# Cross-attention with 64-row score products and 32-column value products, and products between address loads

## The diff under test

The scores of a tile come from two products, each over 64 rows of the queries (8 heads) and 256 columns, into two banks. Of the odd tiles VectorE reads the scores straight from PSUM, finds the largest and subtracts it itself; even tiles go by ScalarE and GpSimd as before. The values (and, apart, a mask of ones that sums the denominators) are the stationary operand, in blocks of 32 columns, and the exponentials stream past them; the result is transposed already, so that the transposes and copies of the output go. The bias of the second feed-forward layer is scaled by ScalarE and added by GpSimd, no longer by VectorE. In front of the experts, two dummy products go and three come after each of the three address loads. The diff leaves out the declaration of the constants' widths and of the semaphores.

```diff
@@ -26,7 +26,8 @@
 H, DH = 16, 8
 HC = P // M
 NC = H // HC
-VW = HC * DH + HC
+VW = HC * DH
+HH = H // 2
 FF0 = 2 * D
 E, HID = 8, 512
 EC = HID // P
@@ -126,7 +127,8 @@
         kT, kbd, vx = sb("kT", [P, B * M]), sb("kbd", [P, B, H, M]), sb("vx", [P, B, NC, VW])
         qT, mx = sb("qT", [P, B * N]), sb("mx", [P, 2, H])
         sd, ex, exT = sb("sd", [P, 2, H, M]), sb("ex", [P, 2, H * M]), sb("exT", [P, 2, H * M])
-        rd, oN, oT = sb("rd", [P, 2, NC, HC]), sb("oN", [P, T, D]), sb("oT", [P, B * N])
+        rd, oN, oT = sb("rd", [P, 2, P]), sb("oN", [P, T, D]), sb("oT", [P, B * N])
+        gb2 = sb("gb2", [P, D])
         h1T = sb("h1T", [P, B, 2, N])
         scores = h1T[:, 0].rearrange("p c (h m) -> p c h m", m=M)
         junk, asum = sb("junk", [P, 2 * HID]), sb("asum", [P, 7])
@@ -204,7 +206,16 @@
         hd, hr, hq4 = (sb(n, [P, 2, I4]) for n in ("hd", "hr", "hq4"))
         hqT = sb("hqT", [P, 2, IC, P])
 
-        bank = [ctx.enter_context(nc.psum_tensor(f"bank{i}", [P, 512], F32)) for i in range(8)]
+        banks = ctx.enter_context(nc.psum_tensor("bank", [P, 8, 512], F32))
+        bank = [banks[:, i] for i in range(8)]
+
+        def score_banks(t):
+
+            k = 2 * (t % 2)
+            return banks[:, k:k + 2, 0:HH * M].rearrange("p r (h m) -> p r h m", m=M)
+
+        def both_rows(ap):
+            return ap.rearrange("p (r h) m -> p r h m", r=2)
 
         block_scales = bank[6][:, 0:4 * 4 * HB].rearrange("p (n q k) -> p n q k", n=4, q=4)
         ham, hsl, hup, hinv = (block_scales[:, n] for n in range(4))
@@ -297,12 +308,14 @@
             for b in range(B):
                 rstd(0, b)
 
-            for i in range(T):
-                k = i % 2
-                pool.wait_ge(s["max_ready"], i + 1)
+            for i in range(0, T, 2):
+                pool.wait_ge(s["max_ready"], i // 2 + 1)
                 if i >= 2:
                     pool.wait_ge(s["exp_ready"], i - 1)
-                nc.gpsimd.tensor_tensor(sd[:, k], scores[:, k], spread(mx[:, k, :], M), ALU.subtract).then_inc(s["s_shifted"], 1)
+                nc.gpsimd.tensor_tensor(sd[:, 0], scores[:, i // 2 % 2], spread(mx[:, 0, :], M), ALU.subtract).then_inc(s["s_shifted"], 1)
+            pool.wait_ge(s["b2_scaled"], 1)
+            pool.wait_ge(d_x[1], 16)
+            nc.gpsimd.tensor_tensor(xs[:], xs[:], gb2[:].unsqueeze(1).broadcast_to([P, T, D]), ALU.add).then_inc(s["b2_ready"], 1)
             for b in range(B):
                 rstd(1, b)
 
@@ -392,28 +405,30 @@
 
             def normalised(b):
                 act.wait_ge(s["xnT_psum"], b + 1)
-                evac(half(xnT, b), bank[2 + b][:]).then_inc(s["xnT_ready"], 1)
+                evac(half(xnT, b), bank[(2, 7)[b]][:]).then_inc(s["xnT_ready"], 1)
 
             def queries(b):
                 act.wait_ge(s["q_psum"], b + 1)
-                nc.scalar.activation(half(qT, b), bank[4 + b][:], ACT.Identity, bias=A("bq")).then_inc(s["q_ready"], 1)
+                nc.scalar.activation(half(qT, b), bank[(4, 6)[b]][:], ACT.Identity, bias=A("bq")).then_inc(s["q_ready"], 1)
 
             normalised(0)
             queries(0)
             for i in range(T + 2):
-                if i < T:
-                    k = i % 2
+                if i < T and i % 2 == 0:
                     act.wait_ge(s["s_psum"], i + 1)
-                    if i >= 2:
-                        act.wait_ge(s["s_shifted"], i - 1)
-                    evac(scores[:, k].rearrange("p h m -> p (h m)"), bank[k][:]).then_inc(s["s_copied"], 1)
+                    if i >= 4:
+                        act.wait_ge(s["s_shifted"], i // 2 - 1)
+                    evac(both_rows(scores[:, i // 2 % 2]), score_banks(i)).then_inc(s["s_copied"], 1)
                 if i == 1:
                     normalised(1)
                 if i == 2:
                     queries(1)
+                if i == 4:
+                    act.wait_ge(d_a2, 16)
+                    nc.scalar.activation(gb2[:], A("b2"), ACT.Copy, scale=tg[:, GX0:GX0 + 1]).then_inc(s["b2_scaled"], 1)
                 if 1 <= i <= T:
                     t = i - 1
-                    act.wait_ge(s["s_shifted"], t + 1)
+                    act.wait_ge(s[("s_shifted", "s_direct")[t % 2]], t // 2 + 1)
                     if t >= 2:
                         act.wait_ge(s["exT_psum"], t - 1)
                     nc.scalar.activation(ex[:, t % 2, :], sd[:, t % 2].rearrange("p h m -> p (h m)"), ACT.Exp,
@@ -423,10 +438,7 @@
                     act.wait_ge(s["exT_psum"], t + 1)
                     if t >= 2:
                         act.wait_ge(s["o_psum"], t - 1)
-                    evac(exT[:, t % 2, :], bank[2 + t % 2][:]).then_inc(s["exT_ready"], 1)
-            for b in range(B):
-                act.wait_ge(s["oT_psum"], HT * (b + 1))
-                evac(half(oT, b), bank[6 + b][:]).then_inc(s["oT_ready"], 1)
+                    evac(exT[:, t % 2, :], bank[4 + t % 2][:]).then_inc(s["exT_ready"], 1)
             for b in range(B):
                 for c in range(2):
                     act.wait_ge(s["ff_hidden_psum"], 2 * b + c + 1)
@@ -670,7 +682,7 @@
             nc.tensor.matmul(bank[0][:, 0:B * M], A("Wk", DC), A("ctxT", DC), start=True, stop=True).then_inc(s["kv_psum"], 1)
             def queries(b):
                 pe.wait_ge(s["xnT_ready"], b + 1)
-                nc.tensor.matmul(bank[4 + b][:], A("Wq"), half(xnT, b), start=True, stop=True).then_inc(s["q_psum"], 1)
+                nc.tensor.matmul(bank[(4, 6)[b]][:], A("Wq"), half(xnT, b), start=True, stop=True).then_inc(s["q_psum"], 1)
 
             start_clock(6)
             transpose_half(0, 2, 0)
@@ -680,23 +692,26 @@
             mm.then_inc(s["kv_psum"], 1)
             queries(0)
             start_clock(4)
-            for i in range(T + 4):
-                if i == 2:
-                    transpose_half(0, 2, 1)
-                if i == 1:
-                    pe.wait_ge(s["kv_ready"], 1)
+            for i in range(T + 3):
                 if i < T:
                     pe.wait_ge(s["q_ready"], i // HT + 1)
                     pe.wait_ge(s["kbd_ready"], i // HT + 1)
+                    if i == 0:
+                        pe.wait_ge(s["kv_ready"], 1)
                     if i >= 2:
-                        pe.wait_ge(s["s_copied"], i - 1)
-                    nc.tensor.matmul(bank[i % 2][:], tok(qT, i), kbd[:, i // HT].rearrange("p h m -> p (h m)"),
-                                     start=True, stop=True).then_inc(s["s_psum"], 1)
+                        pe.wait_ge(s[("s_copied", "s_direct")[i % 2]], i // 2)
+                    for r in range(2):
+                        rows = slice(r * P // 2, (r + 1) * P // 2)
+                        mm = nc.tensor.matmul(bank[2 * (i % 2) + r][:, 0:HH * M], tok(qT, i)[rows],
+                                              kbd[rows, i // HT, 0:HH, :].rearrange("p h m -> p (h m)"), start=True, stop=True)
+                    mm.then_inc(s["s_psum"], 1)
+                if i == 1:
+                    transpose_half(0, 6, 1)
                 if i == 2:
                     queries(1)
                 if i == T + 1:
                     pe.wait_ge(d_h, 16)
-                    pe.wait_ge(s["s_copied"], T)
+                    pe.wait_ge(s["s_copied"], T // 2)
                     keep_clock(2, 0)
                 if 2 <= i <= T + 1:
                     t = i - 2
@@ -704,33 +719,30 @@
                     if t >= 2:
                         pe.wait_ge(s["exT_ready"], t - 1)
                     for c in range(NC):
-                        mm = nc.tensor.transpose(bank[2 + t % 2][:, c * P:(c + 1) * P], tok(ex[:, t % 2], c), ident)
+                        mm = nc.tensor.transpose(bank[4 + t % 2][:, c * P:(c + 1) * P], tok(ex[:, t % 2], c), ident)
                     mm.then_inc(s["exT_psum"], 1)
-                if 3 <= i <= T + 2:
+                if i >= 3:
                     t = i - 3
                     pe.wait_ge(s["exT_ready"], t + 1)
                     if t < 2:
                         pe.wait_ge(s["q_ready"], B)
                     else:
                         pe.wait_ge(s["o_ready"], t - 1)
-                    for c in range(NC):
-                        mm = nc.tensor.matmul(bank[4 + t % 2][:, c * VW:(c + 1) * VW], tok(exT[:, t % 2], c), vx[:, t // HT, c, :],
-                                              start=True, stop=True)
+                    for n in range(2):
+                        for c in range(NC):
+                            values = vx[:, t // HT, c, :] if n == 0 else C("vmask")
+                            mm = nc.tensor.matmul(bank[6 + t % 2][c * VW:(c + 1) * VW, n * P:(n + 1) * P], values, tok(exT[:, t % 2], c),
+                                                  start=True, stop=True)
                     mm.then_inc(s["o_psum"], 1)
-                if i == T + 3:
-                    keep_clock(3, 0)
-                if i >= 4:
-                    t = i - 4
```

(60 more changed lines are left out.)

## What the kernel has to compute

```python
def _L0_xattn_ref(x, y, Wq, bq, Wk, bk, Wv, bv, W1, b1, W2, b2):
    q = (x @ Wq + bq).reshape(B, N, NUM_HEADS, HEAD_DIM)
    k = (y @ Wk + bk).reshape(B, M, NUM_HEADS, HEAD_DIM)
    v = (y @ Wv + bv).reshape(B, M, NUM_HEADS, HEAD_DIM)
    scores = jnp.einsum('bnhd,bmhd->bhnm', q, k) * scale
    attn = jax.nn.softmax(scores, axis=-1)
    out = jnp.einsum('bhnm,bmhd->bnhd', attn, v).reshape(B, N, IMAGE_DIM)
    h = jax.nn.relu(out @ W1 + b1)
    return h @ W2 + b2
...
x = x + jnp.tanh(g_xattn[0]) * _L0_xattn_ref(_layernorm(x, axis=-1), ctx_768, ...)
x = x + jnp.tanh(g_ffn[0]) * _L0_ffn_ref(_layernorm(x, axis=-1), ...)
```

## The kernel as it stood

| what | value |
|---|---|
| median of 3 runs | 188.87 us (188.35 to 190.47) |
| profiled execution, its own time | 188.24 us |
| its span in the trace | 186.4 us |
| TensorE busy | 158.1 us (85%) |
| VectorE busy | 121.9 us (65%) |
| ScalarE busy | 95.4 us (51%) |
| GpSimd busy | 75.9 us (41%) |
| score copy by ScalarE in the loop, one | 0.60 us |
| exponential by ScalarE, one | 0.62 us |
| largest score by VectorE, one | 0.69 us |
| subtraction by GpSimd, one | 1.05 us |
| first score product of the loop starts | 14.13 us |
| first feed-forward product starts | 37.80 us |
| address loads on TensorE's queue, one | 0.31 us |
| first expert product starts | 72.08 us |

### One profiled run, no edit

The page is one execution under the profiler, slowest core; times in us unless marked ns, Lnnn a source line. Parts: engine busy times, 40 slices in busy tenths (PEclk is TensorE's granted clock), DMA queues, the critical chain, the costliest instruction groups (busy, mean ns, idle before and its releaser), DMA issues.

```text
span 186.4 us, 3018 instructions
## 1 busy us (share of the span) xinstructions
PE 158.1 (85%) x937; PEld 108.2 (58%) x937; DVE 121.9 (65%) x408; ACT 95.4 (51%) x233; POOL 75.9 (41%) x77
## 2 busy tenths in 40 slices
PE   4799999999739886989999765889978775988994
PEld 3454578758527626989999332556323522656663
DVE  0682475436974749973423649575498998899992
ACT  2023967468502524856655029331259745858752
POOL 4222564002207767947656424000000046697770
PEclk9966999999985567999999999999999999999999
DMA  5999998000000126001110130000000000000011
GB/s 172 396 250 170 370 325 241 4 0 4 0 0 28 57 75 170 0 16 42 47 42 32 42 113 2 0 4 2 0 0 0 4 0 0 0 0 2 28 32 56
DMA packets 10831, 12.69 MB, mean 68 GB/s; under 512 B 720, under 2 KB 7888, under 8 KB 10688
## 3 DMA queue, kind: packets, MB, share of 16 engines
q1 hardware_dynamic: 9792, 10.49, 20.1%
q0 software_dynamic: 736, 1.51, 2.5%
q10 hardware_dynamic: 288, 0.50, 0.8%
HBM read 9.47 MB, written 3.03 MB: 67 GB/s over the span
## 4 chain that ended last, share of the span: by engine, by line
PE 53%; DVE 22%; DMA 8%; issue 7%; POOL 5%; ACT 4%; POOLq 0%; DVEq 0%
PE bank L831 8%; PE bank L840 7%; PE bank L655 5%; PE bank L693 5%; PE bank L717 4%; DVE st L1057 3%; POOL slots_in L313 3%; DMA xs<-in_x 2%; DVE hmax L1405 2%; PE bank L707 2%; PE bank L982 2%; PE bank L735 2%; PE bank L673 2%; PE bank L998 2%; PE bank L983 2%
## 5 line engine op out<-in xcount | busy, mean ns | idle before, releaser
L655 PE MATMUL bank<-ph 128*128 128x512 f16 x146 | 37.9, 393 | 4.4 <-ACT wdT L384 1.3
L294 POOL TENSOR_TENSOR rs<-ve,mhalf 128x4 f32<-128x4 f32 x8 | 8.3, 1034 | 56.5 <-DVE ve L1064 56.4
L655 PEld LDWEIGHTS bank<-ph 128*128 128x128 f16 x146 | 13.9, 102 | 20.0 <-issue 3.4
L491 ACT ACTIVATE hT<-bank,tb 128x128 f32<-128x128 f32 x58 | 16.6, 368 | 11.3 <-PE bank L831 11.3
L330 POOL DMA_INDIRECT y_tokens<-xg,tok_of x15 | 15.8, 1050 | 10.2 <-DVE xg L1266 5.6
L840 PE MATMUL bank<-w,hT 128*128 x120 | 16.0, 277 | 0.7 <-ACT hT L491 0.7
L840 PEld LDWEIGHTS bank<-w,hT 128*128 128x128 f32 x120 | 14.6, 192 | 1.1 <-issue 1.1
L305 POOL TENSOR_TENSOR sd<-h1T,mx 128x512 f32<-128x512 f32 x8 | 9.4, 1169 | 11.6 <-DVE mx L1112 11.6
L313 POOL DMA_INDIRECT slots_in<-h1T,idx x8 | 8.0, 1000 | 9.9 <-DVE idx L1194 7.8
L1112 DVE TENSOR_REDUCE mx<-h1T 128x16 f32<-128x512 f32 x8 | 5.5, 685 | 9.4 <-ACT h1T L384 9.4
L1057 DVE BATCH_NORM_STATS2 st<-xs 128x6 f32<-128x128 f32 x32 | 7.2, 282 | 5.4 <-DMA xs<-in_x 5.2
(11 more groups left out here) (270 smaller groups left out, 369.9 us busy)
## 6 DMA issues: line engine op xcount, KB each, us to landing
w<-in_moe_w SPq DMA_DIRECT2D x1, 2048.0 KB, 14.8
pl<-in_pk_l SPq DMA_DIRECT2D x1, 1284.5 KB, 9.6
slots_in<-empty SPq DMA_DIRECT2D x1, 967.5 KB, 13.8
xg<-slots_in SPq DMA_DIRECT2D x3, 258.0 KB, 3.2
pa<-in_pk_a SPq DMA_DIRECT2D x1, 648.0 KB, 6.3
pf<-in_pk_f SPq DMA_DIRECT2D x1, 560.0 KB, 14.1
xs<-in_x SPq DMA_DIRECT2D x2, 256.0 KB, 4.7
h1T<-y_tokens SPq DMA_DIRECT2D x2, 256.0 KB, 3.0
```

Of the source, the lines that this page charges most:

```text
L294: nc.gpsimd.tensor_tensor(rs[:, b * HT:(b + 1) * HT], ve[:, b * HT:(b + 1) * HT], mhalf[:], ALU.pow).then_inc(s["rstd_ready"], 1)
L491: nc.scalar.activation(hT[:, t % 2, c, :], bank[t % 2][:, c * P:(c + 1) * P], ACT.Relu, bias=tb1[:, c, t:t + 1]).then_inc(s["h_ready"], 1)
L655: nc.tensor.matmul(bank[k][:].rearrange("p (a b) -> p a b", b=P), HF("ones"), HF("ones").unsqueeze(1).broadcast_to([P, 4, P]), start=True, ...
```

## Timing with the edit

New time over old: 0.985, so faster.

The full change takes 186.83 us (median of 20 runs) against 189.25 us before: ratio 0.985, 95% interval 0.9828 to 0.9871, so about 2.8 us less. The ratio leaves disturbed runs of both kernels out, which is why it is not the quotient of the two medians (0.987, 2.4 us).

A forecast was written before the change was run, and what follows sets the result against it. The prediction took TensorE's chain of waits to bound the attention, 2.26 us per tile falling to 1.9. Savings of 3.5 us there (2.1, 0.8 and 0.7) and 1.2 us at the experts led to 184.3 us, range 181.5 to 187.6.

The forecast's parts named there:

- That TensorE paces the attention before, and that the partial products run together: Attention loop: the chain of waits stays on TensorE, 2.26 us per tile; score halves run together in about 0.43 us.
- the strongest case against the change: Attention: partial products run one after another, 3.0 us per tile against 2.26, 193 us; chance of slower by over 1% 0.09.
- TensorE's 1.9 us per tile: New attention loop: scores about 0.43 us, values 0.8, transposes and some 0.2 for changes of shape, 1.9 us per tile.
- changes of shape: New attention loop on TensorE: some 0.2 us per tile allowed for switching between product shapes.
- The attention's 3.5 us: Attention saving: 2.1 us on some six steady tiles, about 0.8 more at the start, 0.7 at the end.
- VectorE at 1.7 us per tile: New attention loop: reduction 0.69 us, half followed by a subtraction of about that length, two operations of 0.3.
- The dummy products' 1.2 us in front of the experts: Idle stretch before the experts: dummies should hold the clock, saving 1.2 us; nine dummies may end slightly late.
- That all work behind the attention and the experts only moves along: Everything downstream was to move along with the time saved earlier; no cost was counted there.

## Looking back

### Why the prediction was right in direction and too large in size

The main cause of the measured gain of 2.8 us (189.25 to 186.83 us, ratio 0.985) is that the attention costs TensorE less time, 1.80 us per tile where it was 2.26, with score and value products on parts of the array that run together and no transposes of the output: the stage from its first score product to the first feed-forward product shrank from 23.67 to 19.29 us in the profiles, part of which is the clock's. With the new attention alone the kernel took 0.9887 of the old time. That attention also takes the feed-forward bias off VectorE (one operation of 1.28 us in the old loop); no run separates this from the products. Of these 4.4 us, 2.0 were given back 70 us later, where the load of a block of TensorE's code fell into the gather of the experts' rows. I had forecast 4.6 us (184.3 us); the range of 181.5 to 187.6 held the time.

- **That TensorE paces the attention before, and that the partial products run together: right.** Before, the steady part's chain ran through TensorE alone, 2.26 us a tile. After, its tiles follow at 1.80 us where nothing holds them (I had said 1.9). Eight products of 32 weight columns by 128 columns take 0.57 us together, where four full ones of the same streamed length took 0.89 us in the expert stage; one behind the other, eight would need 1.8. Their records show it too: four of them start within 0.02 us of each other, the next four 0.11 us later. On this point hung the strongest case against the change, products that run one after another and a time of 193 us. The Trainium skill (TensorEngine Tiling (Array Packing), Key Properties) says that different tiles can load and multiply in parallel; the trace agrees, with 0.57 us.
- **TensorE's 1.9 us per tile: near 1.80, by errors that cancelled.** I had counted 0.43 us for the scores, 0.44 for the transposes, 0.8 for the values and 0.2 for changes of shape, a term for which no row of the kernel before stood. From start to start it was 0.64, 0.58 and 0.58 us. The two score products do run together (their records start 7 ns apart), but not in half of the old 0.86 us. What the changes of shape cost is in these starts: before, the next group's weights were loaded as the last product of the group began (25.49 us), after, 0.31 us behind it (20.13 and 20.44).
- **The attention's 3.5 us: about right, by parts that were not.** The two profiles differ by 4.4 us in this stage, but part of that is the clock: the granted clock was 0.50 until 17.41 us in the old kernel, over its first 3.3 us of scores, and 1.00 throughout in the new one. Where the old attention started its scores late, at 15.79 us (in the kernel with only the dummies moved), it met 0.8 us of half clock and took 22.75 us. Three other kernels with the new products and the reciprocal took 19.20 to 19.60 us. That makes 3.2 to 3.6 us for the attention; the rest of the 4.4, about 1 us, is not its own as far as these traces tell. By parts of the two profiles: from the first score to the first value product 7.68 to 6.08 us (1.6 saved, I had said 0.8; here lies the clock's part), from the first to the last tile's values 13.52 to 11.97 us (1.55; I had said 2.1), from there to the feed-forward product 2.47 to 1.24 us (1.2; I had said 0.7).
- **VectorE at 1.7 us per tile: wrong.** The reciprocal of 128x128 elements took 0.95 us, not the 0.3 that I counted for it, so VectorE needs 2.15 us per tile and runs without a gap from 24.30 to 28.59 us. TensorE does not follow that pace at once: five tiles come at 1.80 us each, and VectorE's lag reaches it only behind them, as waits of 0.95 and 0.42 us. With an operation of 0.29 us in the reciprocal's place, which leaves the weights unnormalised, the loop was 1.0 us shorter (12.19 to 11.20 us). That the odd tiles' shift (subtracting the largest score) had moved to VectorE did not show: given back to GpSimd, the stage took 19.20 us against 19.29.
- **The dummy products' 1.2 us in front of the experts: too large, by the traces.** They hold the granted clock (1.00 where it was 0.50), and the first expert product falls from 2.08 to 1.16 us. But nine of them end after the slots' rows have landed: alone in the old kernel they save 1.0 us behind the first transposes and start those 0.8 us late. I had named that lateness and set no price on it. From gather to the experts' end, they brought 0.2 us with the old attention and 0.84 with the new. Timed alone the ratio was 0.9915 (0.9867 to 0.9963), by the medians 0.995, both more than the trace accounts for; how much they bring is not settled beyond that.
- **That all work behind the attention and the experts only moves along: this is the step that failed.** It held up to the last expert. Then the gather took 4.49 us instead of 2.82 and the additions behind it 1.51 instead of 1.15. In the profile of the full change a 16 KB instruction packet lies in that gather, for 0.88 us, and from its end on the gather's last 1.2 us of packets follow one another singly. Why the gather loses 1.7 us and not 0.9 stays open. Of the four additions only the last grew, from 0.34 to 0.70 us; a GpSimd operation starts 0.16 us ahead of it there (106.27 and 106.43 us), and behind it in the old kernel (110.39 and 110.31), which no run tests. The change gives TensorE some 150 more instructions up to this point. With 140 idle instructions more, ahead of it, and every buffer where it was, the packet was gone, the gather took 2.79 us and the additions 1.15, and the kernel 185.48 us, ratio 0.9791 (0.975 to 0.9832): faster with more instructions, though the interval just overlaps the full change's (0.9828 to 0.9871). All four traces with such a packet have a gather of 4.1 to 4.5 us, all four without one of 2.7 to 2.9 us. In the old attention the packet never fell into the gather, so its effect there is not shown. The Trainium skill (Runtime: NRT & Kernel Launch, Instruction fetch mechanics) says that each sequencer refills its memory in 16 KiB blocks of 256 instructions by its own DMA queue, and that the cost is mostly hidden; the packet's size agrees; the cost was not hidden here, it was 1.7 us in the gather.
- **What was luck in the profile.** 1.0 us of the profiled difference lies ahead of the attention: the first query product ran 2.08 us at half clock before and 1.12 us after, though TensorE's work ahead of it is the same. Five of six other traces, of new and old attention, show 2.0 to 2.1 us there (the sixth 1.60), so it does not belong to the change.

The sum by the traces, 4.4 for the attention, 0.2 for the experts' stretch, less 2.0 at the gather, is 2.6 us; with 3.2 to 3.6 for the attention it is 1.4 to 1.8. The ratio says 2.8. That 2.6 is near it is partly luck: each trace is one execution, and the new kernel's runs spread from 184.67 to 189.54 us.

### What to carry to other kernels

Before a product is swapped so that results come out transposed, look at what the engine behind it must now do over the full width: here a division by 16 sums per token became one by 128, and VectorE fell behind TensorE, which felt it from the sixth of eight tiles on. When instructions are added to a long program, compare where the instruction packets fall before and after; one that landed in a gather on which everything waits was moved out here with 140 instructions placed where the engine was idle, and the next kernel's count has to be found by its own trace. And fill an idle stretch with dummies only up to the moment when the awaited data land.

### What the runs showed of the hardware that was not expected

- One 16 KB instruction packet in a 512 KB gather went with 1.2 to 1.8 us more for it (4.14 to 4.49 us against 2.73 to 2.91), though the packet took 0.88 to 1.03 us on one engine, and 1.2% of all engines' time in the full change's gather.
- VectorE's reciprocal took 0.95 us for 128 elements per partition and 0.26 us for 16, while a multiplication of 128 took 0.29 us.
- At a change of the products' shape the next weight load started 0.31 us behind the last product's start (20.13 and 20.44 us), where without one it started with it (25.49 us).
- Two score products of 64 rows and 256 columns took 0.66 us in the chain, not half of the 0.86 us of the one full product, though both run together. The second pair of their records starts at 20.13 us, 0.32 us behind the first (19.81) and 0.02 us behind the end of its weight load (20.10), so the load looks like what holds it; no run tests that.
